# The opening of a fused attention and mixture-of-experts kernel as scheduled events, and row maxima 30 steps ahead of the exponentials in place of 40

## The chip, the cores and the metric

The kernel runs on 1 core of one Trainium2 chip. The metric is the device time of one execution, in microseconds (us); the median of several runs stands for a kernel.

## The reference

The input `x` has 8 batches of 512 rows with 128 features, float32.

    xn = layernorm(x)
    s  = attention(xn)                      # 16 heads of width 8, RoPE on Q and K, causal, then W_O
    t  = xn * rsqrt(mean(xn*xn) + 1e-5) * norm_scale
    w  = top-2 of softmax over 8 experts of (t @ gate_w + gate_b)
    g  = silu(xn + sum over experts of w_e * (swiglu(t @ w1_e + b1_e) @ w2_e + b2_e))
    out = x + s * g

## The kernel before

Every engine walks the same hand-written timeline, in its own instruction order. `timeline()` puts named events at steps `(i, k)`: `i` is a stage from -2 to 9, `k` a step from 0 to 39. In stage `i` from 0 to 7 a step also issues, for batch `i`, one unit of scores with keys on the partitions (`score_keys_by_queries`, L935) and its exponential on ScalarE (L581). Five units make two heads. The exponentials need the negated row maximum of each row, which is folded into the query stack as three bf16 rows. So the row maxima are found first, from scores with queries on the partitions (`score_queries_by_keys`, L966, and `row_maxima`, L786, on VectorE). They run one stage ahead, 40 steps: in stage `i` they belong to batch `i + 1` (L919, L1096). After each half of a batch `msplit` (L801, VectorE) splits the maxima, `mT` transposes them (TensorE, ScalarE), and SyncE writes them to DRAM (`mout`, L397) and reads them into the stack (`min`, L403). TensorE waits for that in steps 0 and 20 (L941).

Before the timeline, each engine has an opening of its own, written out by hand:
- SyncE loads `x` (8 DMAs, L367) and ten small tensors (L372), zeroes the DRAM buffer `sorted_d` (4 DMAs, L377), then stores the normalised rows (L381) and their transposes (L384), batch by batch.
- GpSimd makes constants, then fills both pairs of stacks `ks`, `qs` (L510, L511). Four memsets of 128x4096.
- VectorE takes the row statistics (L694, L697), adds epsilon (L699), finishes the reciprocal root `rs` with one Newton step (L702), normalises 32 tiles (L717), clears the PV bank (L720), scales `gate` once all ten small tensors are in (L722), and finds the second root `rr` (L725).
- TensorE transposes the 32 tiles (L932) into four banks, ScalarE copies them out (L576).

Stage -2 then holds Q, K and RoPE of batch 0, the splitting of Q and K into three bf16 parts (`cut`, L345: sum, rest and low, on GpSimd except for the batches in `CUT_BY_DVE`), the router's logits (64 matmuls, one batch of events, L993), `route` (L748, VectorE: top 2 of 8 experts, ranks by two matmuls, slots; it ends with `routed`, L784), `rowt` (L637, ScalarE scales the rows) and the stack loads (18 DMAs, L431). Logits and ranks lie in the two banks of the row maxima's scores, so the first such score waits for `routed` (L974). Stage -1 holds the row maxima of batch 0, Q, K and cuts of batch 1, and from step 5 the first of 64 indirect DMAs on GpSimd that scatter the rows, each row to the slots of its two experts (L550, one a step). Stage 0 holds the exponentials of batch 0, the rest of the scatters and the scaling of `w1` (L830).

The experts' tiles (72 of 128 rows, three steps of lag) run in stages 1 to 5, 15 slots to a stage (L136). The first weight copy writes over `xall`, the source of the scatters, so ScalarE waits there for all 64 (L655), SyncE before the first tile load (L446). The first tile event is `F` at (1, 0). From (6, 0) on GpSimd gathers results with 64 indirect DMAs (L564), three chunks ahead at most, and VectorE mixes the eight chunks (`mix`, seven parts to a chunk, L886). The loads of a chunk wait for the chunk before (L458).

Of the kernel before, what the change touches and what calls it, by code (L numbers as in the profile page):

```python
# [7 lines left out]
F32 = mybir.dt.float32  # L8
# [8 lines left out]
P = 128  # L17
# [43 lines left out]
CUT_BY_DVE = (2,)  # L61
# [9 lines left out]
def timeline():  # L71
# [13 lines left out]
    for b in range(B):  # L85

# [4 lines left out]
        for c in range(4):  # L91
            put(i, q0 + c, "Q", (b, c))
        for name, k in (("sum", 4), ("hi", 5), ("rest", 7), ("mid", 8), ("low", 10)):
            put(i, q0 + k, name, b)
        put(i, 24 if b == 1 else q0 + 11, "parts", b)
        put(i, 25 if b != 0 else q0 + 12, "stack", (b, 0))
        put(i, 39 if b > 1 else 26 if b == 1 else q0 + 13, "stack", (b, 1))
# [21 lines left out]
    put(-2, 5, "logits", 0)  # L119
    put(-2, 6, "rank", 0)  # L120
    put(-2, 6, "route", 0)
    put(-2, 39, "wload", 0)
    put(-2, 12, "rowt", 0)
    put(-2, 12, "clear", 0)
    put(-2, 14, "e2", 0)
# [42 lines left out]
SLOTS = 15  # L168
SCATTER_FIRST = 34
# [37 lines left out]
def build(nc, x_h, wq_h, wv_h, wo_h, cos_h, sin_h, scale_h, gate_w_h, gate_b_h, w1_h, b1_h, w2_h, b2_h, out_h):  # L207
    ctx = ExitStack()
    with ctx:
# [39 lines left out]
        scale, gate = sb("scale", [P, 1]), sb("gate", [P, E])  # L249
        gate_b = sb("gate_b", [P, E])  # L250
# [10 lines left out]
        LOGIT_BANK, RANK_BANK = S_BANK  # L261
# [75 lines left out]
        def st_bank(b, k):  # L337

            return bank[:, k % 4 if b == B - 1 else ST_BANK[k % 2], :]
# [21 lines left out]
        def _(sp):  # L361
# [12 lines left out]
            sp.wait_ge(zeroed, 1)  # L374
            z_d = sorted_d.rearrange("(p q r) d -> q p (r d)", p=P, q=4)
            for q in range(4):
                sp.dma_start(z_d[q], zero).then_inc(zero_rows, 16)  # L377

            for b in range(B):
                sp.wait_ge(rows_ready, NQ * (b + 1))  # L380
                sp.dma_start(xn_rows[b], xall[:, NQ * b:NQ * (b + 1), :]).then_inc(xn_out, 16)  # L381
            for b in range(B):
                sp.wait_ge(xnT_copied, b + 1)
                sp.dma_start(xnT_d[:, b * S:(b + 1) * S], xnT[:, b * S:(b + 1) * S]).then_inc(xnT_out, 16)  # L384
# [90 lines left out]
        def _(pool):  # L475
# [30 lines left out]
            made(nc.gpsimd.memset(onef, 1.0))  # L506
            assert n_made[0] == CONSTS
# [63 lines left out]
        def _(act):  # L571
            act.wait_ge(r_dve, R_VAR)
            nc.scalar.activation(sq[:, :], va[:, :], ACT.Sqrt).then_inc(sq_done, 1)
            for b in range(B):
                act.wait_ge(xnT_ready, b + 1)
                nc.scalar.copy(xnT[:, b * S:(b + 1) * S], bank[:, b % 4, :]).then_inc(xnT_copied, 1)  # L576
                if b == 3:
                    act.wait_ge(r_dve, R_MS)
                    nc.scalar.activation(sq[:, :], va[:, :], ACT.Sqrt).then_inc(sq_done, 1)
# [575 lines left out]
```

## Time and profile before

| | |
|---|---|
| median of 3 runs | 593.78 us (593.18 to 594.95) |
| the profiled execution | 590.32 us, span 588.5 us |
| TensorE busy | 472.5 us (80%) |
| VectorE busy | 481.4 us (82%) |
| ScalarE busy | 353.0 us (60%) |
| GpSimd busy | 390.0 us (66%) |
| mean granted TensorE clock | 0.925 |

The span is the time from the first to the last instruction. PE is TensorE, PEld its weight loads, DVE VectorE, ACT ScalarE, POOL GpSimd, SPq the DMA issues of SyncE. A busy share is a mean over stages that differ: the opening (to about 60 us), the row maxima alone (to about 98), stage 0 (to about 152), five stages with experts' tiles (158 to 483), and the two last. DMA-issuing instructions of SyncE and ScalarE don't count as busy; the indirect DMAs of GpSimd do.

### The profile page before, as it was taken

How to read it: one execution, taken by the hardware profiler on the slowest of the kernel's cores; microseconds unless marked ns; L12 is line 12 of the kernel's file. 1: busy time of each engine (PE TensorE's matmuls, PEld its weight loads, DVE VectorE, ACT ScalarE, POOL GpSimd, SP SyncE). 2: the span in 40 equal slices, each digit the busy share in tenths (PEclk: the TensorE clock that was granted, in tenths of full speed). 3: DMA queues.
4: the chain of work that ended last, by engine and by line, in shares of the span. 5: the costliest groups of instructions: out<-in, count | busy, mean ns of one | idle time of the engine just before them, and what ended most of it. 6: DMA issues, size and time to landing. Idle time of an engine off the chain costs nothing.

```text
span 588.5 us, 11831 instructions
## 1 busy us (share of the span) xinstructions
PE 472.5 (80%) x3638; PEld 300.8 (51%) x3690; DVE 481.4 (82%) x1775; ACT 353.0 (60%) x679; POOL 390.0 (66%) x511
## 2 busy tenths in 40 slices
PE   0390765977499999989999989989999987877874
PEld 0280211433275666666676666666676654333532
DVE  7938897788587989889897979889897986897563
ACT  0236010564475877686876867686876865555862
POOL 9341387777456967597666867597666867777750
PEclk9985755889799999999999999999999999998997
DMA  9957927316221334206321444206331435454562
GB/s 275 343 196 144 229 90 157 111 52 177 75 74 37 110 92 92 64 25 164 70 74 38 112 85 90 64 26 164 72 72 37 113 90 139 119 163 127 149 172 72
DMA packets 71817, 67.02 MB, mean 114 GB/s; under 512 B 9499, under 2 KB 63387, under 8 KB 69659
## 3 DMA queue, kind: packets, MB, share of 16 engines
q1 hardware_dynamic: 67659, 57.87, 37.4%
q0 software_dynamic: 4096, 8.40, 5.0%
q8 instruction: 30, 0.49, 0.4%
q14 instruction: 32, 0.26, 0.2%
HBM read 37.78 MB, written 28.45 MB: 113 GB/s over the span
## 4 chain that ended last, share of the span: by engine, by line
PE 30%; DVE 28%; POOL 18%; issue 12%; DMA 7%; SPq 2%; ACT 2%; ACTq 0%; DVEq 0%; POOLq 0%
POOL sorted_d L550 11%; DVE bank L795 9%; PE bank L1020 7%; DVE lin L861 4%; PE bank L982 4%; PE bank L1049 4%; PE bank L1092 3%; PE bank L953 3%; PE bank L1080 3%; DVE glu L857 2%; DMA xs<-sorted_d 2%; DVE rowmax L795 2%; DMA xall<-xn_d 2%; PE bank L1070 2%; PE bank L1028 2%
## 5 line engine op out<-in xcount | busy, mean ns | idle before, releaser
L795 DVE CUSTOM_DVE_ANT_0 bank<-bank,mask 128x512 f32<-128x512 f32 (+3 forms) x512 | 240.4, 515 | 41.3 <-PE bank L982 39.8
L600 ACT ACTIVATE probs<-bank 128x512 f32<-128x512 f32 x320 | 188.6, 603 | 96.5 <-PE bank L963 64.1
L982 PE MATMUL bank<-ks,qs 96*128 96x512 bf16 (+3 forms) x512 | 133.1, 323 | 43.6 <-DVE rowmax L795 28.4
L538 POOL TENSOR_SCALAR lin<-lin,xall 128x128 f32<-128x128 f32 x144 | 90.7, 640 | 82.2 <-DVE lin L861 82.2
L953 PE MATMUL bank<-qs,ks 128*128 128x384 bf16 (+3 forms) x460 | 104.3, 297 | 3.6 <-ACT probs L600 2.0
L982 PEld LDWEIGHTS bank<-ks,qs 96*128 96x128 bf16 x512 | 45.7, 102 | 95.9 <-DVE rowmax L795 61.2
L1020 PE MATMUL bank<-probs,vs 128*16 128x512 f32 (+3 forms) x1024 | 84.3, 449 | 2.0 <-ACT probs L600 0.7
L550 POOL DMA_INDIRECT sorted_d<-xall,index x64 | 62.8, 981 | 19.1 <-issue 19.1
L795 DVE DVE_READ_ACCUMULATOR2_ANT rowmax<- 128x1 f32 x512 | 73.0, 143 | 0.0
L661 ACT COPY xall<-weights 128x840 f32 x72 | 64.2, 892 | 7.6 <-DMA sorted_d<-xall,index 6.1
L953 PEld LDWEIGHTS bank<-qs,ks 128*128 128x128 bf16 x512 | 47.7, 99 | 35.0 <-issue 4.7
L522 POOL TENSOR_SCALAR_AFFINE_SELECT probs<-probs 128x384 f32<-128x384 f32 (+1 forms) x120 | 56.0, 498 | 9.5 <-ACT probs L600 9.5
L564 POOL DMA_INDIRECT xall<-y_d,index x48 | 47.6, 993 | 15.1 <-issue 14.2
L542 POOL TENSOR_TENSOR lin<-lin,glu 128x256 f32<-128x256 f32 x72 | 52.5, 730 | 6.0
L1092 PE MATMUL bank<-slot,xall 128*128 128x128 f32 x288 | 47.0, 286 | 9.5 <-issue 4.9
L861 DVE TENSOR_SCALAR lin<-bank,xall 128x128 f32<-128x128 f32 x144 | 52.0, 404 | 0.0
L668 ACT COPY slot<-bank 128x256 f32<-128x256 f32 (+1 forms) x75 | 27.6, 368 | 40.6 <-PE bank L1085 37.5
L1092 PEld LDWEIGHTS bank<-slot,xall 128*128 128x128 f32 x288 | 39.3, 190 | 21.4 <-issue 12.2
L1020 PEld LDWEIGHTS bank<-probs,vs 128*16 128x16 f32 x1024 | 23.8, 97 | 49.7 <-issue 44.7
L1080 PE MATMUL bank<-xall,lin 128*128 128x128 f32 x288 | 45.8, 282 | 0.7
L1028 PE MATMUL bank<-slot,xall 128*128 128x128 f32 x288 | 43.6, 274 | 0.8
L857 DVE TENSOR_SCALAR glu<-bank,xall 128x128 f32<-128x128 f32 x144 | 43.7, 346 | 0.0
(157 smaller groups left out, 718.3 us busy)
## 6 DMA issues: line engine op xcount, KB each, us to landing
parts_d<-parts SPq DMA_DIRECT2D x8, 768.0 KB
ks<-parts_d SPq DMA_DIRECT2D x96, 64.0 KB
sorted_d<-probs SPq DMA_DIRECT2D x4, 1152.0 KB, 8.6
xs<-sorted_d SPq DMA_DIRECT2D x72, 64.0 KB, 2.2
y_d<-slot SPq DMA_DIRECT2D x72, 64.0 KB, 1.5
xall<-in_x SPq DMA_DIRECT2D x16, 256.0 KB, 4.6
xp<-xnT_d SPq DMA_DIRECT2D x14, 256.0 KB, 4.7
qs<-parts_d SPq DMA_DIRECT2D x16, 192.0 KB
```

The costliest lines, as they stand in the source:

```text
L522: nc.gpsimd.affine_select(out=blk, in_=blk, compare_op=ALU.is_ge, fill=0.0, base=0, pattern=[[0, blk.shape[1]], [1, P]], channel_multiplie ...
L538: nc.gpsimd.tensor_scalar(lin[:, a % HBUF, at], lin[:, a % HBUF, at], chosen[:, a % WBUF, LIN_B + c:LIN_B + c + 1], None, ALU.add).then_in ...
L550: nc.gpsimd.indirect_dma_start(out=sorted_d, out_offset=bass.IndirectOffsetOnAxis(ap=index[:, s, t:t + 1], axis=0), in_=xall[:, t, :], in_ ...
L600: nc.scalar.activation(dst, src, ACT.Exp, scale=float(DH) ** -0.5).then_inc(exp_done, 1)
L661: nc.scalar.copy(chosen[:, a % WBUF, :], src).then_inc(weights_chosen, 1)
L795: ins = v.tensor_tensor_reduce(out=scores, in0=scores, in1=mask[:, S - w:S], scale=1.0, scalar=LEAST, op0=ALU.add, op1=ALU.max, accum_out= ...
L861: ins = v.tensor_scalar(lin[:, a % HBUF, P * c:P * (c + 1)], src[:, I + P * c:I + P * (c + 1)], w[:, LIN_LO + c:LIN_LO + c + 1], w[:, LIN_ ...
L953: ins = nc.tensor.matmul(out[:, col:col + w], ks[par][:, h, P * kt:P * (kt + 1)], qs[par][:, h, P * kt:S], start=(n == 0 or not by_pe), st ...
L982: ins = nc.tensor.matmul(out[:, col:col + w], qs[par][0:MROW, h, P * qt:P * (qt + 1)], ks[par][0:MROW, h, 0:w], start=True, stop=True, ski ...
L1020: ins = nc.tensor.matmul(bank[32 * c:32 * c + VC, PV_BANK, P * kt:S], vs[:, kt, HG * g + c, :], probs[:, g % 2, c, PT_AT[kt]:PT_AT[kt] + w ...
L1080: nc.tensor.matmul(dst[:, Y_AT], hid[:, a % HBUF, P * c:P * (c + 1)], w[:, W2_AT + D * c:W2_AT + D * (c + 1)], start=(c == 0), stop=False)
L1092: nc.tensor.matmul(dst[:, P * c:P * (c + 1)], w[:, P * c:P * (c + 1)], slot[:, a % FBUF, X_AT], start=True, stop=True)
```

## The change

The opening becomes events of stage -2, batch by batch. Normalising (`norm`), transposing (`T`), copying (`xnT`), storing (`xnout`) and the logits of one batch follow each other, with the Q matmuls (now apart from their `rope`) of batches 0 and 1 among them. All of batch 1's Q, K and cuts come before `route`; the cuts of batch 0 move to VectorE. The transposes use banks 0, 2 and 3, the logits the PV bank, the ranks bank 1, so the row maxima's scores no longer wait for `routed`; the other scores do. The zeroing DMAs are issued by ScalarE, once the last load of `x` is in. GpSimd fills the second pair of stacks after all rows are normalised. The small `tensor_scalar` operations of the chain become `tensor_tensor` with a constant from two new tiles. VectorE scales `gate` (and so waits for the ten small loads) before it normalises. The 64 scatters start at (-1, 0).

Row maxima lead by `SKEW` = 30 steps; msplit, mT, mout and min move 10 steps later. In the last batch the exponentials get four banks from step 12 (`WIDE`), not from 0. The experts' slots start at (1, 4) and are spread evenly to the end of stage 5.

```diff
+FFN_FIRST = 4
+SKEW = 30
+WIDE = STEPS - SKEW + 2
-CUT_BY_DVE = (2,)
+CUT_BY_DVE = (0, 2)
...
+    for b in range(B):
+        put(-2, 2 * b, "norm", b)
+        put(-2, 2 * b, "T", b)
+        put(-2, 2 * b + 1, "xnT", b)
+        put(-2, 2 * b + 1, "xnout", b)
+        put(-2, 2 * b + 9, "logits", b)
+        put(-2, 21, "xnTout", b)
+    for c in range(4):
+        put(-2, 3 + 2 * c, "Q", (0, c))
+        put(-2, 7 + 2 * c, "rope", (0, c))
+    for name, k in (("sum", 13), ("hi", 14), ("rest", 15), ("mid", 16), ("low", 17), ("parts", 18)):
+        put(-2, k, name, 0)
+    for half in range(2):
+        put(-2, 19, "stack", (0, half))
+        put(-2, 25, "stack", (1, half))
+    put(-2, 15, "ms", 0)
+    put(-2, 18, "rr", 0)
+    put(-2, 18, "clear", 0)
+    for c in range(4):
+        put(-2, 14 + c, "Q", (1, c))
+        put(-2, 19 + c, "rope", (1, c))
+        put(-2, 18 if c < 3 else 22, "rowt", c)
+    for name, k in (("sum", 20), ("hi", 21), ("rest", 22), ("mid", 23), ("low", 24), ("parts", 25)):
+        first(-2, k, name, 1)
+    put(-2, 24, "rank", 0)
+    put(-2, 24, "route", 0)
...
         for f in range(2):
-            k = 20 * (f + 1)
+            k = 20 * (f + 1) + STEPS - SKEW
...
-        m = n - SCATTER_FIRST
-        put(-1 if m < 0 else 0, n + 5 if m < 0 else m, "scatter", n)
+        put(-1, n, "scatter", n)
...
-        i, k = 1 + n // SLOTS, (n % SLOTS) * STEPS // SLOTS
+        i, k = divmod(STEPS + FFN_FIRST + n * (5 * STEPS - FFN_FIRST) // (NF + LAG), STEPS)
...
-        LOGIT_BANK, RANK_BANK = S_BANK
+        T_BANKS, LOGIT_BANK, RANK_BANK = (0, 2, 3), PV_BANK, 1
...
-            return bank[:, k % 4 if b == B - 1 else ST_BANK[k % 2], :]
+            return bank[:, k % 4 if b == B - 1 and k >= WIDE else ST_BANK[k % 2], :]
...
-            for par in range(2):
-                nc.gpsimd.memset(ks[par][:, :, :].bitcast(F32), BF16_ONES).then_inc(stacks_made[par], 1)
-                nc.gpsimd.memset(qs[par][:, :, :].bitcast(F32), 0.0).then_inc(stacks_made[par], 1)
+            nc.gpsimd.memset(ks[0][:, :, :].bitcast(F32), BF16_ONES).then_inc(stacks_made[0], 1)
+            nc.gpsimd.memset(qs[0][:, :, :].bitcast(F32), 0.0).then_inc(stacks_made[0], 1)
...
                     elif name == "clear":
 
+                        pool.wait_ge(rows_ready, NT)
+                        nc.gpsimd.memset(ks[1][:, :, :].bitcast(F32), BF16_ONES).then_inc(stacks_made[1], 1)
+                        nc.gpsimd.memset(qs[1][:, :, :].bitcast(F32), 0.0).then_inc(stacks_made[1], 1)
...
         def _(act):
+            act.wait_ge(x_in[B - 1], 16)
+            act.wait_ge(zeroed, 1)
+            z_d = sorted_d.rearrange("(p q r) d -> q p (r d)", p=P, q=4)
+            for q in range(4):
+                act.dma_start(z_d[q], zero).then_inc(zero_rows, 16)
             act.wait_ge(r_dve, R_VAR)
...
-            link(v.tensor_scalar(va[:, :], mv[:, :, 1], EPS, None, ALU.add))
+            dve.wait_ge(consts_made, CONSTS)
+            link(v.tensor_tensor(va[:, :], mv[:, :, 1], eps[:, :].to_broadcast([P, NT]), ALU.add))
...
             dve.wait_ge(small_in, 16 * SMALL_LOADS)
-            link(v.tensor_scalar(gate[:, :], gate[:, :], scale[:, 0:1], None, ALU.mult))
+            link(v.tensor_tensor(gate[:, :], gate[:, :], scale[:, :].to_broadcast([P, E]), ALU.mult))
...
+                    elif name == "norm":
+                        for t in range(NQ * a, NQ * (a + 1)):
+                            v.tensor_scalar(xall[:, t, :], xall[:, t, :], mv[:, t, 0:1], rs[:, t:t + 1],
+                                            ALU.subtract, ALU.mult).then_inc(rows_ready, 1)
...
-                if -1 <= i < B - 1:
-                    row_maxima(i + 1, k)
+                if 0 <= i * STEPS + k + SKEW < B * STEPS:
+                    row_maxima(*divmod(i * STEPS + k + SKEW, STEPS))
...
+                if b == 0 and k == 0:
+                    pe.wait_ge(routed, 1)
...
-                if b == 0 and k == 0:
-
-                    pe.wait_ge(routed, 1)
-
```

## Rows read from the trace of the kernel before

**Rows 1.** The chain of waits in order of time (start, us, what).

```profile
66.94 2.33 POOL qk L349
69.45 1.18 POOL sorted_d L550
...
82.60 0.96 POOL sorted_d L550
...
154.51 2.23 DMA sorted_d<-xall,index
```

**Rows 2.** Row maxima and stage 0 on VectorE's timeline.

```profile
85.57 0.70 DVE L795 CUSTOM_DVE_ANT_0 bank<-bank,mask 128x512 f32<-128x512 f32 x1
...
93.41 0.70 DVE L795 CUSTOM_DVE_ANT_0 bank<-bank,mask 128x512 f32<-128x512 f32 x1
...
101.53 0.70 DVE L795 CUSTOM_DVE_ANT_0 bank<-bank,mask 128x512 f32<-128x512 f32 x1 [3.26 <-PE bank L982]
...
152.59 0.34 DVE L811 TENSOR_SCALAR msplit<-rowmax 128x32 bf16<-128x32 f32 x1
```

**Rows 3.** Windows, stages 1-5 and 6: us, busy by engine, PEclk, DMA.

```profile
158.50:482.80 324.30, 303.68 (x2506) 215.42 (x2545) 283.60 (x1087) 243.31 (x473) 228.94 (x348) 0.99 0.33 80
482.80:540.00 57.20, 43.79 (x345) 21.70 (x347) 47.68 (x177) 30.96 (x55) 42.92 (x46) 0.94 0.50 134
```

**Rows 4.** Timeline of the opening: start, us, engine and line.

```profile
10.74 0.64 SPq L372 DMA_DIRECT2D b_raw<-in_b_t  x1
...
11.42 3.17 SPq L377 DMA_DIRECT2D sorted_d<-probs  x4
...
13.52 6.30 DVE L699 TENSOR_SCALAR va<-mv 128x32 f32<-128x32 f32 x1
16.27 3.51 POOL L511 MEMSET qs<- 128x4096 f32 x1
...
22.15 8.29 DVE L717 TENSOR_SCALAR xall<-xall,mv,rs 128x128 f32<-128x128 f32 x32
...
34.43 9.54 PE L994 MATMUL bank<-gate,probs 128*128 128x8 f32 x64
...
44.00 0.42 DVE L751 TENSOR_TENSOR glu<-bank,rr 128x256 f32<-128x256 f32 x1 [8.68 <-PE bank L994]
...
59.34 0.18 DVE L784 TENSOR_SCALAR expert<-o_sb 1x72 int32<-1x72 f32 x1
```

**Rows 5.** DMA issues of the opening: KB each, median us to landing.

```profile
b_raw<-in_b_t SPq DMA_DIRECT2D x1, 4.0 KB, 2.8
```

**Rows 6.** The window of the zeroing DMAs, columns as in 3.

```profile
13.40:24.80 11.40, 1.39 (x6) 1.17 (x7) 10.72 (x22) 0.50 (x2) 6.38 (x2) 1.00 0.95 392
```

**Rows 7.** DMA queues in the window 87 to 89 us: packets, MB, share.

```profile
q1 hardware_dynamic: 580, 0.58, 86.9%
q0 software_dynamic: 30, 0.07, 12.1%
```

**Rows 8.** An operation with two inputs in SBUF beside one of GpSimd.

```profile
328.33 2.13 POOL L355 TENSOR_TENSOR parts<-qk,parts 128x1024 bf16<-128x1024 f32 x1
...
329.99 0.76 DVE L871 SCALAR_TENSOR_TENSOR lin<-tanh_g,lin 128x256 f32<-128x256 f32 x1
...
L871 DVE SCALAR_TENSOR_TENSOR lin<-tanh_g,lin x72: 415/420/764, 169.4 to 480.3; 128x256 f32<-128x256 f32 x72
```

**Rows 9.** TensorE's timeline where the experts' tiles start.

```profile
158.69 0.44 PE L1085 MATMUL bank<-ident,xs 128*128 128x128 f32 x1 [7.33 <-ACT xall L661]
```

**Rows 10.** The end: VectorE's mixes of two chunks.

```profile
546.98 0.69 DVE L917 SCALAR_TENSOR_TENSOR xall<-xall 128x512 f32<-128x512 f32 x1
...
553.11 0.75 DVE L901 TENSOR_TENSOR xall<-xall 128x512 f32<-128x512 f32 x1 [2.33 <-DMA xall<-xn_d]
```

**Rows 11.** Splitting a half's maxima (DVE) and reading them back (SPq).

```profile
291.87 0.18 DVE L811 TENSOR_SCALAR msplit<-rowmax 128x32 bf16<-128x32 f32 x1
...
298.57 0.25 SPq L409 DMA_DIRECT2D qs<-m_d  x1
```

More of the change, by code:

```diff
@@ L85, in timeline @@
     for b in range(B):
+        put(-2, 2 * b, "norm", b)
[23 more added lines that the diff above has]
+    put(-2, 24, "route", 0)
+    put(-2, 26, "e2", 0)
+    put(-2, 39, "wload", 0)
+    for b in range(B):
         i = b - 2
@@ L90, in timeline @@
             put(i, q0 - 3, "xq", b)
[L91 to L97, printed above, removed]
+            for c in range(4):
+                put(i, q0 + c, "Q", (b, c))
+                put(i, q0 + c, "rope", (b, c))
+            for name, k in (("sum", 4), ("hi", 5), ("rest", 7), ("mid", 8), ("low", 10)):
+                put(i, q0 + k, name, b)
+            put(i, q0 + 11, "parts", b)
+            put(i, 25, "stack", (b, 0))
+            put(i, 39, "stack", (b, 1))
         for f in range(2):
-            k = 20 * (f + 1)
+            k = 20 * (f + 1) + STEPS - SKEW
             put(b - 1, k, "msplit", (b, f))
@@ L117, in timeline @@
         put(b, 52, "WO", b)
[L119 to L125, printed above, removed]
     put(0, 8, "weigh", 0)
@@ L249, in build @@
         scale, gate = sb("scale", [P, 1]), sb("gate", [P, E])
+        eps, three_halves = sb("eps", [P, 1]), sb("three_halves", [P, 1])
         gate_b = sb("gate_b", [P, E])
@@ L372, in _ @@
                 sp.dma_start(dst, src).then_inc(small_in, 16)
[L374 to L384, printed above, removed]
             for i, k, events in steps():
                 for name, a in events:
-                    if name == "xv":
+                    if name == "xnout":
+                        sp.wait_ge(rows_ready, NQ * (a + 1))
+                        sp.dma_start(xn_rows[a], xall[:, NQ * a:NQ * (a + 1), :]).then_inc(xn_out, 16)
+                    elif name == "xnTout":
+                        sp.wait_ge(xnT_copied, a + 1)
+                        sp.dma_start(xnT_d[:, a * S:(a + 1) * S], xnT[:, a * S:(a + 1) * S]).then_inc(xnT_out, 16)
+                    elif name == "xv":
                         if a == 0:
@@ L605, in _ @@
                 for name, a in events:
-                    if name == "oc":
+                    if name == "xnT":
+                        act.wait_ge(xnT_ready, a + 1)
+                        nc.scalar.copy(xnT[:, a * S:(a + 1) * S], bank[:, T_BANKS[a % 3], :]).then_inc(xnT_copied, 1)
+                    elif name == "ms":
+                        act.wait_ge(r_dve, R_MS)
+                        nc.scalar.activation(sq[:, :], va[:, :], ACT.Sqrt).then_inc(sq_done, 1)
+                    elif name == "oc":
                         b, g = a
@@ L707, in rsqrt @@
                 link(v.tensor_tensor(rt[:, :], rt[:, :], va[:, :], ALU.mult))
[L708 removed]
+                link(v.scalar_tensor_tensor(rt[:, :], rt[:, :], -0.5, three_halves[:, :].to_broadcast([P, NT]), ALU.mult, ALU.add))
                 link(v.tensor_tensor(dst, dst, rt[:, :], ALU.mult))
             rsqrt(rs[:, :], 1)
[L712 to L720 removed]
             dve.wait_ge(small_in, 16 * SMALL_LOADS)
[L723 removed]
+            link(v.tensor_tensor(gate[:, :], gate[:, :], scale[:, :].to_broadcast([P, E]), ALU.mult))
             assert n_r[0] == R_GATE
[L725 to L726 removed]
             def te(ap):
@@ L784, in route @@
                 v.tensor_scalar(expert[:, :], esum[0:1, :], float(E - 1), None, ALU.min).then_inc(routed, 1)
+                v.memset(bank[:, PV_BANK, :], 0.0).then_inc(pv_zeroed, 1)
             def row_maxima(b, k):
@@ L926, in _ @@
             pe.wait_ge(ident_made, 2)
-            for b in range(B):
-                pe.wait_ge(rows_ready, NQ * (b + 1))
-                if b >= 4:
-                    pe.wait_ge(xnT_copied, b - 3)
-                for t in range(NQ):
-                    ins = nc.tensor.transpose(bank[:, b % 4, P * t:P * (t + 1)], xall[:, NQ * b + t, :], ident[:, :])
-                ins.then_inc(xnT_ready, 1)
             def score_keys_by_queries(b, k):
@@ L989, in _ @@
                 for name, a in events:
-                    if name == "logits":
-                        pe.wait_ge(xnT_copied, B)
+                    if name == "T":
+                        pe.wait_ge(rows_ready, NQ * (a + 1))
+                        atleast(pe, xnT_copied, a - 2)
+                        for t in range(NQ):
+                            ins = nc.tensor.transpose(bank[:, T_BANKS[a % 3], P * t:P * (t + 1)], xall[:, NQ * a + t, :], ident[:, :])
+                        ins.then_inc(xnT_ready, 1)
+                    elif name == "logits":
+                        pe.wait_ge(xnT_copied, a + 1)
                         pe.wait_ge(r_dve, R_GATE)
-                        for t in range(NT):
+                        for t in range(NQ * a, NQ * (a + 1)):
                             ins = nc.tensor.matmul(bank[:, LOGIT_BANK, E * t:E * (t + 1)], xnT[:, P * t:P * (t + 1)], gate[:, :],
```

50 lines of the change are left out of this document (20 added, 30 removed).

## The prediction

> **What bounds the kernel now.** I read the chain of waits first, then the timeline where the chain changes its engine, then the windows. The chain leaves the opening on GpSimd: the cut of batch 1 at 66.94, which waited for RoPE operations that stand between row maxima, then 64 scatters from 69.45 to 154.51 [rows 1]. The other engines finish stage 0 at 152.6 and wait [rows 2]. The first tile event on TensorE is at 158.69, released by the weight copy that waited for the last scatter [rows 9]. From there to 482.8 TensorE is busy for 303.68 of 324.3 us, which is 94% [rows 3], so this part is bound by amount of work. So three things count: when the last scatter starts, how much work lies between the first tile and the gathers, and what stage 7 gets. All below is summed against the profiled execution (span 588.5, 590.32 us). The median of the runs is 593.78, which is 1.006 times that, and a result is scaled by it. About 0.3% is what a measurement can tell from no change.
>
> **The opening, up to the normalising.** The addition of epsilon takes 6.30 us for 32 columns and ends with GpSimd's last memset at 19.78 [rows 4]. As `tensor_tensor`, and with two memsets fewer on GpSimd (which then ends near 13.1), it takes some 0.2 us, and is over at 13.7. From its end to the first normalised tile it was 22.15 - 19.82 = 2.33 [rows 4]; three small operations of about 0.22 leave this piece and one comes in, so 1.9: the tiles could start at 15.6. But VectorE now waits for all ten small loads first. The last is issued at 10.74 and lands after 2.8, at 13.5 [rows 4, 5], with the zeroing DMAs behind it on the same queue. Now ScalarE issues those on its own queue from about 10.4, when the last x is in, and their four issues (3.17 on SyncE [rows 4]) end near 13.6, which costs the root nothing. The zeroing takes 11.4 us of all DMA engines [rows 6], 2.85 for each of four DMAs. How two queues share is not seen at this place. The nearest rows are at 87 to 89 us: GpSimd issues a scatter every 1.3 us, and 30 packets of its queue went beside 580 of the other [rows 7], some two packets on each DMA engine in 2 us. So a queue with work can wait for a long turn of the other. Bounds: no delay (13.5), and all four DMAs ahead (13.5 + 11.4 = 24.9). I take two, 5.7: the small loads are in at 19.2 and the tiles start at 19.4.
>
> The Trainium skill (DMA: Bandwidth & Descriptors, Queues, rings and completion order) says that each DMA engine takes turns between rings a whole packet of several descriptors at a time. By it a ring with many tiny descriptors needs more turns than the zeroing has, and the load would end behind nearly all of it. That is rival C.
>
> **From there to `routed`.** Before, it was 44.00 - 22.15 = 21.85 to the first operation of `route` [rows 4]. Now VectorE has, up to `rr`: tiles 8.3, four RoPE 2.7, three cuts at 1.2, the two chains 1.9, and waits of some 4 us for Q, for hi and for mid, in all 20.5. Then comes the RoPE of (1, 0), 0.65, which frees the bank for TensorE's Q (1, 3), 0.9, and behind that 24 of the 64 logits matmuls (9.54 for 64 [rows 4], 3.6 for 24). Sum 25.6: route starts at 45.0. It takes 59.52 - 44.00 = 15.5 [rows 4]. Rest and low of batch 1 now run on GpSimd beside it, 2.13 each. An operation with two inputs in SBUF that met one of these ended at 330.75, 0.29 after GpSimd's, and took 0.76 in place of 0.42 [rows 8]. So each can hold VectorE for up to its 2.13: between 0 and 4.3, I take 3.0, as nearly all of route has two inputs in SBUF. `routed` at 63.5 (59.52 before).
>
> The Trainium skill (SBUF — State Buffer, Who interferes with whom) states that an operation of VectorE with two SBUF inputs waits for one of GpSimd that reads SBUF. Row 329.99 agrees; a change that keeps the small operations out of `tensor_scalar` doesn't escape this, and without it the sum would be 3.0 lower.
>
> Not on the path: the second pair of stacks is filled in 8.7 us of GpSimd from the last tile on, ahead of its cut; the 18 + 18 stack loads and the 8 stores of xnT on SyncE end before the scores that need them; `wload` comes 5 us or more later than before, and is wanted only at step 20 of stage 0. Cover for all of this is route itself; without it some 5 us would show.
>
> **Scatters.** They start at 63.7, with no cut in between, at (154.51 - 82.60) / 56 = 1.284 each [rows 1]. The last starts at 63.7 + 63 x 1.284 = 144.6, was 154.51. The first tile followed 158.69 - 154.51 = 4.18 later [rows 1, 9]: 148.8, a gain of 9.9. Does the rest arrive in time? Row maxima take (93.41 - 85.57) / 10 = 0.784 a step [rows 2]; 30 steps, a split of 0.9 and the clearing of the PV bank (0.5) bring stage 0 to 88.6; stage 0 took 152.6 - 101.5 = 51.1 [rows 2], and four steps more at that rate are 5.1: 144.8. The scatters are late by 4 us, as they were by 6.
>
> **The steady part.** The first tile stands at step 4, so of 200 steps of scores 196 are left beside the same 72 tiles. A step costs TensorE 43.79 / 40 = 1.09 (stage 6, no tiles [rows 3]); four are 4.4 (bounds 0, if the chain between engines rules, and 4 x 324.3 / 200 = 6.5).
>
> **The end.** Ten steps of row maxima, 7.8 us of VectorE, move from ahead of stage 0 into steps 0 to 9 of stage 7. There the mixes form a chain: a chunk's last part frees its buffers, and the load that follows holds the next until 6.1 us after that part's start [rows 10]. After step 10 the row maxima hide in those 6.1 us; only the seven steps up to the end of the mix at 546.98 are stretched, from 547.7 - 540.0 = 7.7 to 7 x 1.43 = 10.0 (stage 6 has 57.2 / 40 a step [rows 3]): 2.3. Bounds 0 and 7.8.
>
> Sum: -9.9 - 4.4 + 2.3 = -12.0. Span 576.5, run 578.3, median 581.7; I say 582.
>
> **The rivals.**
> A is the forecast, 0.45.
> B: the two queues don't hinder each other, for the small loads have most of their way behind them when the zeroing starts. Tiles start 3.8 earlier: 577.9, and 574.9 if route isn't held by the cuts either. For it: only some 1.5 us of small loads are left. 0.24.
> D: the skew gives nothing: four steps are worth 0 and stage 7 pays all 7.8. 4.4 + 5.5 more than A: 591.7. Against it: 94% busy TensorE, and the 6.1 us in each chunk. 0.09, of it 0.04 beyond -0.3%.
> E, the other side: the maxima come back too late. From the split to the issue of the read took 291.87 to 298.57, 6.7, of which 6 are its placing four steps later, and some 2 more to landing [rows 11]. Before, the next 20 steps covered it, now 10: 10 x 324.3 / 200 = 16.2 us in the steady part, 7.8 in stage -1. It decides from a trip of 16.2 us on; 14 halves would have to lose 1 us each to turn -12.0 into slower by over 0.3%. Twice the trip seen gives 14 x 1.2 = 17 more than A, 598. 0.05.
> That the change doesn't do what it says (scatters still start late) is in C and D.
>
> Range: 575 to 589 leaves out D and E. Faster by over 0.3%: A, B, C and half of D, 0.90; within 0.3%: 0.05; slower 0.05.
>
> **What would show it.** Epsilon 0.2 us at 13.5; first tile normalised at 15.6 (B), 19.4 (A) or 25 (C); `route` from about 45, with one or two operations in it of up to 2 us while GpSimd cuts; `routed` near 63.5; 64 scatters without a break, the last near 144.6; first tile event 4.2 later; TensorE 94% busy after it; the gathers from about 471; steps 0 to 7 of stage 7 longer by 2.3. I am wrong if stage 0 ends after the scatters, if the first scores of a half wait for the read of the maxima, or if stages 1 to 5 take over 324 us.

## The result: slower, and where the profile after puts the time

The changed kernel takes 618.95 us (614.51 to 621.66), the kernel before 594.37 beside it: ratio 1.041, 95% interval 1.034 to 1.047. The forecast was 582 us, with a chance of 0.05 for slower, so it missed in sign. The profiled execution took 619.21 us, span 617.5. Runs more than 1.5% above the fastest of their kernel are left out of the ratios and intervals below, but not of the medians, and the traces of e4 (591.48 us) and e11 (585.44) are of such runs.

The opening first. Timeline of the kernel after, to the first normalised tiles (start us, us, engine, line; a bracket tells the idle time before and its releaser):

```profile
10.97 3.25 ACTq L598 DMA_DIRECT2D sorted_d<-probs  x4
11.35 0.64 SPq L396 DMA_DIRECT2D b_raw<-in_b_t  x1
...
14.13 0.19 DVE L727 TENSOR_TENSOR va<-mv,eps 128x32 f32<-128x32 f32 x1
14.25 1.28 ACT L600 ACT_TABLE_LOAD   x1 [14.25 <-issue]
...
25.17 0.17 DVE L741 TENSOR_TENSOR gate<-gate,scale 128x8 f32<-128x8 f32 x1 [8.04 <-DMA b_raw<-in_b_t]
25.38 1.88 DVE L836 TENSOR_SCALAR xall<-xall,mv,rs 128x128 f32<-128x128 f32 x7
...
52.64 0.42 DVE L766 TENSOR_TENSOR glu<-bank,rr 128x256 f32<-128x256 f32 x1 [4.23 <-PE bank L1019]
53.10 2.30 DVE L767 TENSOR_TENSOR glu<-glu,gate_b 128x256 f32<-128x256 f32 x1
55.43 0.42 DVE L758 TENSOR_REDUCE slot<-glu 128x32 f32<-128x256 f32 x1
55.89 0.42 DVE L759 TENSOR_TENSOR lin<-glu,slot 128x256 f32<-128x256 f32 x1
56.35 2.33 DVE L760 TENSOR_TENSOR lin<-lin,slot 128x256 f32<-128x256 f32 x1
...
52.99 2.12 POOL L376 TENSOR_TENSOR qk<-qk,parts 128x1024 f32<-128x1024 f32 x1 [2.15 <-ACT parts L656]
56.27 2.12 POOL L379 TENSOR_TENSOR parts<-qk,parts 128x1024 bf16<-128x1024 f32 x1 [1.16 <-ACT parts L659]
```

The epsilon addition fell from 6.30 [rows 4] to 0.19 us. But the last small load, issued at 11.35, came in at 25.1: VectorE stood still for 8.04 us, and the first tile is normalised at 25.38, later than the 22.15 of before. That is rival C in full. In `route`, two operations with both inputs in SBUF took 2.30 and 2.33 us for 0.42, each while GpSimd ran a cut. The first scatter is at 72.26.

The chain of waits where the experts begin (start, us, what):

```profile
154.13 6.87 DMA sorted_d<-xall,index
...
161.94 0.90 ACT xall L688
...
162.93 0.45 PE bank L1110
```

So the last scatter starts 0.4 us sooner than before, its transfer takes 4.6 us longer (6.87 against 2.23 [rows 1]) and lands 4.3 us later, and the first tile event is at 162.93, was 158.69 [rows 9]. Meanwhile SyncE's queue holds the stack loads of batch 2, issued from 150.81 to 154.28; before, they came behind the last scatter, at 157.69. In e8 (below) they stand behind it again, and it takes 2.23; no run tries this by itself.

Even so the exponentials are level: each of 320 steps has one, and in the table below the 61st, that of (1, 20), starts at 194.6 after and 194.7 before. The loss is behind it. The windows from there to the exponential of (6, 0), before and then after, columns as in [rows 3]:

```profile
194.70:483.60 288.90, 270.21 (x2245) 191.88 (x2281) 256.38 (x987) 217.85 (x426) 207.74 (x318) 1.00 0.34 82
```

```profile
194.60:506.70 312.10, 276.21 (x2274) 199.05 (x2308) 268.54 (x1001) 221.66 (x427) 210.74 (x323) 0.98 0.31 77
```

This stretch grew by 23.2 us, of the 26.9 that the last exponential is late; from (6, 0) to the end of the kernel it is 110.8 us, was 104.9. The work is nearly the same (2308 weight loads of TensorE against 2281), but TensorE is busy for 88% of the stretch, not 94%. The waits in the stretch 165 to 500 of after name something that was small before, 2.3 us in the last line here:

```profile
PEld bank L1110 <- DMA xs<-sorted_d: 10.8, 7, 3.0
PE bank L1110 <- DMA xs<-sorted_d: 9.2, 6, 2.8
...
PEld bank L1085 <- DMA xs<-sorted_d: 2.3, 3, 1.4
```

TensorE waits for `xs`, the gathered tokens of an expert's tile. SyncE loads them `XLOAD_AHEAD` = 5 steps ahead of the tile. A late load shows twice, once as a wait of the weight load and once of its matmul, so TensorE lost about 11 us by it, half of the 23.2.

### The profile page after: what moved, and what is told of

The parts are those of the page before. It is cut to its first block, busy times and chain, and to the rows that moved or that the text cites. A ratio compares the mean times of both kernels' runs of the same rounds, so it can differ in the third digit from the quotient of the medians.

```text
span 617.5 us, 11845 instructions
## 1 busy us (share of the span) xinstructions
PE 474.4 (77%) x3638; PEld 306.3 (50%) x3690; DVE 491.4 (80%) x1778; ACT 355.3 (58%) x679; POOL 383.7 (62%) x510
## 4 chain that ended last, share of the span: by engine, by line
PE 27%; POOL 21%; DVE 19%; DMA 16%; issue 9%; SPq 5%; ACT 2%; ACTq 0%; DVEq 0%; another core or an unknown queue 0%; POOLq 0%
POOL sorted_d L572 10%; DMA xs<-sorted_d 7%; PE bank L1045 6%; DVE bank L811 5%; PE bank L1001 4%; PE bank L1074 3%; SPq L449 3%; DMA parts_d<-parts 3%; POOL lin L560 3%; DMA b_raw<-in_b_t 2%; PE bank L976 2%; DVE lin L890 2%; DMA xall<-xn_d 2%; PE bank L1117 2%; PE bank L1105 2%
## 5 line engine op out<-in xcount | busy, mean ns | idle before, releaser
L1045 PE MATMUL bank<-probs,vs 128*16 128x512 f32 (+3 forms) x1024 | 87.7, 461 | 3.9 <-POOL probs L541 2.2
L572 POOL DMA_INDIRECT sorted_d<-xall,index x64 | 63.6, 994 | 33.1 <-issue 19.2
L1117 PE MATMUL bank<-slot,xall 128*128 128x128 f32 x288 | 47.2, 287 | 8.0 <-issue 4.0
L1045 PEld LDWEIGHTS bank<-probs,vs 128*16 128x16 f32 x1024 | 26.2, 99 | 50.2 <-issue 44.9
L1117 PEld LDWEIGHTS bank<-slot,xall 128*128 128x128 f32 x288 | 41.0, 194 | 19.1 <-issue 11.4
L1105 PEld LDWEIGHTS bank<-xall,lin 128*128 128x128 f32 x288 | 38.5, 193 | 17.6 <-issue 15.8
L1053 PE MATMUL bank<-slot,xall 128*128 128x128 f32 x288 | 45.0, 280 | 1.2 <-issue 0.4
```

What stands on the lines that cost most here:

```text
L572: nc.gpsimd.indirect_dma_start(out=sorted_d, out_offset=bass.IndirectOffsetOnAxis(ap=index[:, s, t:t + 1], axis=0), in_=xall[:, t, :], in_ ...
L1045: ins = nc.tensor.matmul(bank[32 * c:32 * c + VC, PV_BANK, P * kt:S], vs[:, kt, HG * g + c, :], probs[:, g % 2, c, PT_AT[kt]:PT_AT[kt] + w ...
L1105: nc.tensor.matmul(dst[:, Y_AT], hid[:, a % HBUF, P * c:P * (c + 1)], w[:, W2_AT + D * c:W2_AT + D * (c + 1)], start=(c == 0), stop=False)
L1117: nc.tensor.matmul(dst[:, P * c:P * (c + 1)], w[:, P * c:P * (c + 1)], slot[:, a % FBUF, X_AT], start=True, stop=True)
```

## The experiments

Times in this table are medians; the ratio is to the kernel before in the same job. (1, 0) and the stretch from (1, 20) to (6, 0) are between starts of exponentials in the trace. "xs" is TensorE's wait for `xs` in that stretch, matmuls and weight loads added, so about twice the time lost. The kernel before had medians of 594.33 beside e1 to e4, 596.88 beside e5 to e8, 594.03 beside e9 to e12 and 592.57 beside e13 to e16: between rows of different groups the ratios tell more than the medians.

| kernel | us | ratio, 95% interval | (1, 0) at | stretch | xs |
|---|---|---|---|---|---|
| before | 594.37 | 1 | 158.5 | 288.9 | 3.9 |
| after | 618.95 | 1.041 (1.034 to 1.047) | 153.1 | 312.1 | 20.0 |
| e1 after, old slots | 594.45 | 1.003 (0.999 to 1.008) | 154.1 | 289.6 | 1.2 |
| e2 after, lead 40 | 615.06 | 1.038 (1.029 to 1.046) | 151.7 | 312.9 | 22.9 |
| e3 after, zeroing behind small loads | 614.95 | 1.028 (1.017 to 1.038) | 147.4 | 317.2 | 23.8 |
| e4 after, old slots, lead 40 | 589.15 | 0.985 (0.975 to 0.994) | 153.4 | 290.8 | 8.2 |
| e5 after, xs 8 steps ahead | 603.83 | 1.017 (1.007 to 1.027) | 152.6 | 301.5 | 0 |
| e6 after, regular slots moved by 4 | 630.85 | 1.064 (1.053 to 1.075) | 152.6 | 319.1 | 50.1 |
| e7 the same, moved by 2 | 628.47 | 1.060 (1.048 to 1.072) | 156.1 | 315.9 | 38.8 |
| e8 e4 with e3 | 586.69 | 0.987 (0.977 to 0.997) | 151.8 | 288.5 | 3.3 |
| e9 e6, xs 8 ahead | 595.64 | 1.004 (1.000 to 1.008) | 151.6 | 289.2 | 0 |
| e10 before, new slots | 613.9 | 1.036 (1.029 to 1.043) | 153.4 | 314.6 | 22.1 |
| e11 e8, xs 8 ahead | 578.48 | 0.976 (0.969 to 0.982) | 153.0 | 286.6 | 0 |
| e12 e8, cuts of batch 1 late, on VectorE | 587.34 | 0.989 (0.984 to 0.994) | 151.5 | 291.2 | 5.5 |
| e13 before, xs 8 ahead | 590.71 | 0.998 (0.993 to 1.002) | 158.8 | 286.5 | 0 |
| e14 e11, new slots | 592.89 | 1.003 (0.999 to 1.006) | 149.6 | 297.4 | 0 |
| e15 e11, lead 30 | 587.97 | 0.992 (0.988 to 0.996) | 151.8 | 288.8 | 0 |
| e16 e7, xs 8 ahead | 600.16 | 1.016 (1.009 to 1.024) | 150.3 | 293.0 | 0 |

### Which part of the change costs: e1, e2, e4, e10

```diff
 e1, e4
-i, k = divmod(STEPS + FFN_FIRST + n * (5 * STEPS - FFN_FIRST) // (NF + LAG), STEPS)
+i, k = 1 + n // SLOTS, (n % SLOTS) * STEPS // SLOTS
 e2, e4
-SKEW = 30
-WIDE = STEPS - SKEW + 2
+SKEW = 40
+WIDE = 0
```

e1: 

> The changed kernel with the experts' slots placed as before: 15 to a stage from step 0, the same places in each stage. In the changed kernel the exponentials stand level with the old ones at step (1, 20) and are 23 us behind at (6, 0). Theory S (slots): the even spread drifts against the five-step units and the fixed events, and costs those 23 us; then this run is at 594 to 599 us, and each stage takes about 66 us again. Theory K (skew): the maxima that lead by only 30 steps put their split, transposition and DMA round trip beside other events; then this run stays at 614 to 620 us.

e2: 

> The changed kernel with the row maxima 40 steps ahead again, and four banks for the last batch from step 0; the slots keep their even spread. Theory K (skew): 590 to 597 us, stages of about 66 us. Theory S (slots): the steady part stays 20 us or more slower, 612 to 620 us, with at most 4 us from the last stage.

e4: 

> The changed kernel with both undone, skew 40 and slots as before, so that only the new opening is left. If S and K hold the whole loss: 592 to 597 us, for the opening alone starts its last scatter at 154.13 where it was 154.51. If the loss comes from something else in the new order (RoPE apart from Q, the banks), it stays above 605 us.

With the slots of before the time fell by 24.5 us (e1: theory S). With the lead of 40 steps alone it fell by 3.9 (e2: against theory K), and the intervals of the two ratios overlap. So the slots carry the loss. e4 against e1 says what the shorter lead costs where the slots are those of before: 5.3 us by the medians, 1.9% (11 us) by the ratios, whose intervals don't meet. The new opening alone (e4) is 1.5% faster than before (0.6 to 2.5%), and faster than either of its two forecasts.

e10 puts the new slot formula, and nothing else, into the kernel before.

> The kernel before, with nothing of the change but the slots of the expert tiles spread over stages 1 to 5 (begun at step 4, 2.61 steps apart). Theory S (the slots alone make the change slower): 594 and some 22 to 26 us, as the kernel after lost against the same kernel with the slots of before (618.95 against 594.45): 614 to 622, with a wait for xs of 15 to 30 us. If the cost comes only together with the new opening or the shorter lead of the row maxima: 594 to 605.

It took 613.9, with 22.1 us of waits for `xs`: the slots alone do it, whatever the opening and the lead.

### What the slots do: e5, e6, e7, e9

```diff
 e5, e9
-XLOAD_AHEAD = 5
+XLOAD_AHEAD = 8
 e6, e9
-i, k = divmod(STEPS + FFN_FIRST + n * (5 * STEPS - FFN_FIRST) // (NF + LAG), STEPS)
+i, k = divmod(STEPS + FFN_FIRST + n * 8 // 3, STEPS)
 e7
+i, k = divmod(STEPS + 2 + n * 8 // 3, STEPS)
```

e5: 

> The kernel after, with each load of gathered tokens (xs from sorted_d) issued 8 steps ahead of its expert tile in place of 5; the slots stay spread as the change has them. Known so far: with the slots of before the time is 594.5, with the spread slots 615 to 619; from step (1,20) to (6,0) the trace shows 289.6 against 312.1 us. Theory X (the spread slots put the loads behind waits on SyncE's queue, so that expert tiles start late; TensorE waits 20.0 us for xs in the stretch 165 to 500, in before 3.9): the wait goes below 6 us and the time comes back by 8 to 20 us, 599 to 611. Theory P (the slots meet the fixed events of a stage, stacks and the first attention products, at bad steps, whatever the loads do): within 3 us of 617, 614 to 622. Theory R (slots closer together, 2.61 steps in place of 2.67): also no gain from this edit.

e6: 

> The kernel after, with the slots again 15 to a stage (8 steps for 3 slots, as before the change), but begun at step 4 of stage 1 in place of step 0, as the change begins them. The pattern is then the same in each stage, and moved by 4 steps against the stacks and the attention products. Theory R (rate or drift): the stretch (1,20) to (6,0) comes back to some 290 us and the time to 594 to 599, with 1 to 3 us for the later end. Theory P (phase): each stage loses some 3 to 5 us as on average in after, stretch 303 to 315, time 608 to 622, with the same excess at the same steps in each stage. Theory X (loads at waits): as P, with TensorE's wait for xs at 15 to 25 us.

e7: 

> As the run with slots moved by 4 steps, but moved by 2 steps: 8 steps for 3 slots, begun at step 2 of stage 1. Theory R: 594 to 598, no different from the move by 4. Theory P: another time than the move by 4 by more than 3 us, anywhere from 594 to 625, since other slots meet the fixed steps (three slots repeat every 8 steps, so a move by 2 is the one furthest from both no move and a move by 8 of those between). Theory X: the wait for xs in the stretch 165 to 500 goes with the time, 1 us for 1 us within a factor of two.

e9: 

> The run with slots moved by 4 steps (630.85 us, TensorE's waits for xs in the stretch 165 to 500 together 50.1 us), with each load of gathered tokens issued 8 steps ahead in place of 5. Theory X (the move puts the loads behind waiting instructions on SyncE's queue, at steps 25 and 39 of each stage; the tile then starts late): the waits for xs go below 8 us and the time comes back by 22 to 36 us, to 595 to 609. Theory P (the tiles meet the stage's own events at bad steps, and the loads are only a sign of it): it stays above 620. Theory X with P for the rest: between, and above the 603.8 that the spread slots left with the same edit.

e6 and e7 have the same pattern in each stage, as before, and the same distance between slots. They only begin 4 or 2 steps later, and are the slowest of all, e6 slower than any theory had it. That rejects theory R. They differ by 2.4 us only, so theory P's test by two phases didn't come out as it said, and neither did theory X's: TensorE's waits (50.1 and 38.8) are much further apart than the times. Earlier loads won back 15.1 us in e5 and 35.2 in e9, as theory X had it. In e5 that is about half of what the slots cost: the stretch falls from 312.1 to 301.5, and with the slots of before (e1) it is 289.6.

SyncE's timeline in e6 and then TensorE's shows one of the waits:

```profile
270.92 1.18 SPq L449 DMA_DIRECT2D qs<-parts_d  x3
272.45 2.00 SPq L449 DMA_DIRECT2D ks<-parts_d  x6
274.50 0.35 SPq L467 DMA_DIRECT2D xs<-sorted_d  x1
...
278.02 0.22 PE L1107 MATMUL bank<-xall,ones 128*128 128x128 bf16 x1
281.14 0.33 PE L1110 MATMUL bank<-ident,xs 128*128 128x128 f32 x1 [2.90 <-DMA xs<-sorted_d]
```

The tile's load stands in the same step as the nine stack loads, behind them on SyncE (which first waited for the split parts) and behind their 768 KB on the DMA engines. The view of the tile `xs` for this one load gives its landing, and who waited:

```profile
  PEld bank L1110: 3.1, 1
  PE bank L1110: 2.9, 1
...
DMA to landing us min/median/max: 6.6/6.6/6.6
```

The median over the whole stretch is 2.7. Stack loads stand at steps 25 and 39 of each stage, and nothing says so in the formula of the slots. Loads 5 steps ahead of slots 0, 2, 5, 8, ... fall on steps 24 and 27, 37 and 0: never on 25, 26 or 39. Moved by 4 they fall on 25 and 39, moved by 2 on 26 and 39, nine loads in stages 1 to 5 in either case. Each trace has nine waiting tiles, and they are these nine (in e6 the 11th, 16th, 26th, 31st and so on to the 71st of 72); e6:

```profile
PEld bank L1110 <- DMA xs<-sorted_d: 26.1, 9, 4.1
PE bank L1110 <- DMA xs<-sorted_d: 24.0, 9, 3.9
```

The spread slots put five loads on these steps, in each stage at other places. In the trace of after all five tiles wait, and two whose load stands one step behind them, at step 0. With the load 8 steps ahead the trace of e9 has the same order on SyncE (257.82 the stack loads, 261.68 the tile's), and TensorE's next tile has no wait, since what it needs came earlier:

```profile
257.82 1.32 SPq L449 DMA_DIRECT2D qs<-parts_d  x3
259.19 2.44 SPq L449 DMA_DIRECT2D ks<-parts_d  x6
261.68 0.35 SPq L467 DMA_DIRECT2D xs<-sorted_d  x1
...
264.90 0.28 PE L1110 MATMUL bank<-ident,xs 128*128 128x128 f32 x1
```

The wait costs more than its length. Windows of e6 at a wait of 3.91 us (us, PE busy, clock, DMA share, GB/s), then matmuls of one shape ahead of it and behind it:

```profile
204.00:208.00 4.00, 3.19 (x26) 1.00 0.71 134
208.00:212.00 4.00, 0.69 (x2) 0.91 0.45 91
212.00:216.00 4.00, 4.00 (x31) 0.67 0.14 37
216.00:220.00 4.00, 4.00 (x40) 1.00 0.17 47
```

```profile
203.38 0.61 PE L1053 MATMUL bank<-slot,xall 128*128 128x128 f32 x4
...
211.31 0.48 PE L1110 MATMUL bank<-ident,xs 128*128 128x128 f32 x1 [3.91 <-DMA xs<-sorted_d]
...
212.43 1.06 PE L1053 MATMUL bank<-slot,xall 128*128 128x128 f32 x4
```

Four matmuls took 1.06 us in place of 0.61: TensorE went on at the lower of its two clock levels (1.2 GHz for 2.4) for 3.4 us, which the granted clocks of 0.91 and 0.67 show. After the wait of 2.90 it did not, and four such matmuls took 0.61. In the whole stretch the granted clock of e6 is at the lower level for 20.5 us, that of e9 never. Over the stretch e6 and e9 have the same matmuls (2298 and 2299), and TensorE is busy 10.0 us longer in e6:

```profile
192.40:511.50 319.10, 282.20 (x2298) 199.69 (x2298) 263.65 (x993) 221.51 (x429) 211.82 (x324) 0.97 0.32 75
```

```profile
184.80:474.00 289.20, 272.24 (x2299) 194.86 (x2298) 261.86 (x994) 221.04 (x429) 212.08 (x324) 1.00 0.33 82
```

Of the 29.9 us between the two stretches a third is thus slower matmuls. The rest is idle time; the matmuls' waits for `xs` are 24.0 in e6 and none in e9, so some 4 us of them are won back elsewhere. Even so e9 is no faster than before, though its (1, 20) comes 9.9 us sooner and its stretch is as long: behind (6, 0) it takes 120.2 us to the end, the kernel before 104.9. Its tiles end four steps later; what the 15 us are was not looked into.

### What is left of the slots' cost: e14, e16

e14 is e11 (below) with the spread slots, e16 is e7 with the loads 8 steps ahead.

e14: 

> The run with the opening mended and early loads (578.48 us), with the slots spread as in the change. Theory D (the drift of the slots through the stage, or their phase, costs some 8 to 12 us by itself, loads early or not): 586 to 591, with the stretch (1,20) to (6,0) at 295 to 302 us in place of 286.6. Against D (the 8 us of before came from the shorter lead together with the slots): 577 to 582, stretch 285 to 290.

e16: 

> The run with slots moved by 2 steps (628.47 us, waits for xs 41.8 us), with the loads 8 steps ahead. Theory X: waits below 8 us and 595 to 604. Of the rest: if a phase of 2 steps is bad by itself, the stretch (1,20) to (6,0) stays at 295 to 302 as with the spread slots; if it is the drift that costs there, this run, which has none, comes to 286 to 291, as the move by 4 did (289.2).

No tile waits for `xs` in either, yet e14 is 14.4 us over e11 (ratios 1.003 and 0.976), its stretch 297.4 against 286.6. So theory D holds, with a time 1.9 us above its range: the spread slots cost by themselves, about as much as by their late loads. e16's stretch of 293.0 lies between the two numbers that were to tell drift from phase, so they are not told apart. One thing differs that can be read: the GLU product of VectorE, two inputs in SBUF, 66 to 68 times in the stretch. In the groups by form its mean is 462 ns before and 633 in e16:

```profile
L900 DVE SCALAR_TENSOR_TENSOR lin<-tanh_g,lin 128x256 f32<-128x256 f32 x67 | 42.4, 633 | 0.0
```

It is 488 in e9, 554 in after, 486 in e14. That is 12 us more of VectorE than before in e16, and two in e14. That it is what lengthens e16's stretch was not tested, and e14's remaining loss stays open.

### The lead of the row maxima: e15

> The run with the opening mended and early loads (578.48 us), with row maxima 30 steps ahead in place of 40. By the pair without these mends (594.45 against 589.15) the shorter lead costs 5 us: 582 to 586, lost after step (6,20). If the prediction's step were right (four steps less at the head): 572 to 576.

587.97 against 578.48: the shorter lead costs 9.5 us here, more than expected, and 5.3 between e1 and e4; by the ratios it is 1.6 and 1.9%. The traces show 1.8 (e15 against e11) and 1.6 us (e1 against e4) of it between (6, 0) and the last exponential, about the 2.3 of the forecast. Nothing was won for it ahead of stage 1: (1, 0) is at 151.8 and 153.0, and at 154.1 and 153.4. The traces show why. In the view of the tile `qs` of after, among those who waited for the read of the maxima:

```profile
  PEld bank L976: 8.7, 2
```

The longer of the two, 6.7 us, is at 101.8, where stage 0 begins. All nine kernels with a lead of 30 have such a wait there, of 6.0 to 13.0 us; with a lead of 40 the longest is 1.8. So the ten steps of row maxima (7.8 us) that stage 0 no longer stands behind go to the maxima's trip through DRAM. The GLU product's mean rises too, 461 to 553 ns, some 6 us of VectorE in the stretch; it is 458 to 463 wherever lead and slots are those of before. The rest of the 9.5 is not located: e11's trace is 7 us longer than its median.

### The opening: e3, e8, e12

```diff
 e3, e8
-act.wait_ge(x_in[B - 1], 16)
+act.wait_ge(small_in, 16 * SMALL_LOADS)
 e12
-CUT_BY_DVE = (0, 2)
+CUT_BY_DVE = (0, 1, 2)
-put(-2, 25, "stack", (1, half))
+put(-1, 25 + half, "stack", (1, half))
-    for name, k in (("sum", 20), ("hi", 21), ("rest", 22), ("mid", 23), ("low", 24), ("parts", 25)):
-        first(-2, k, name, 1)
+    for name, k in (("sum", 5), ("hi", 6), ("rest", 8), ("mid", 9), ("low", 11), ("parts", 24)):
+        put(-1, k, name, 1)
```

e3: 

> The changed kernel, but ScalarE issues the four zeroing DMAs only when all ten small loads are in. VectorE waited 8.04 us for the last small load before it normalised. Theory Q (the zeroing on a second queue goes ahead of the small loads): that wait falls to under 1 us, the first scatter starts 7 to 8 us earlier, and the time falls to about 611 us. Rival: the steady part takes the gain back, since it is bound by order and not by its start; then 616 to 620 us with the first tile event still 7 us earlier. Second rival: the small loads are late for another reason (the x loads ahead of them); then the wait stays at 8 us.

e8: 

> The opening of the change with the slots of before, row maxima 40 steps ahead, and the four zeroing transfers of ScalarE's queue behind the small loads in place of behind the last token load. Slots and skew as before left 589.15 with the zeroing ahead. If the opening bounds the start of stage 1 by the routing's end (theory O: the zeroing held the small loads 8.0 us; step (1,0) came 5.7 us sooner when it was mended in the kernel after), then 582 to 586, (1,0) at 147 to 149. If what is won ahead of stage 1 is lost again inside the stages (theory L, as was seen with the spread slots, where 5.7 us became 2.1 by (6,0)): 587 to 590, with the stretch (1,20) to (6,0) longer than 290.8.

With the zeroing behind the small loads, the timeline of e3:

```profile
13.88 0.19 DVE L727 TENSOR_TENSOR va<-mv,eps 128x32 f32<-128x32 f32 x1
18.81 0.35 DVE L733 RECIPROCAL rs<-sq 128x32 f32<-128x32 f32 x1 [4.74 <-ACT sq L600]
...
20.10 0.17 DVE L741 TENSOR_TENSOR gate<-gate,scale 128x8 f32<-128x8 f32 x1
20.30 3.94 DVE L836 TENSOR_SCALAR xall<-xall,mv,rs 128x128 f32<-128x128 f32 x15
```

The small loads are in at 14.0, so the tiles start 5.1 us sooner, not the 7 to 8 that were expected. Now ScalarE's root is what is late, by 4.74: it stands behind the four DMA issues on its own queue, which wait for the small loads. (1, 0) is 5.7 sooner. In the trace 2.1 of it are left at (6, 0): the stretch, with 23.8 us of waits for `xs`, took back the rest. With the slots of before it is worth 2.5 by the medians (e4 to e8) and nothing by the ratios (0.985 and 0.987); (1, 0) is at 151.8, later than theory O had it, and the stretch is no longer than in e4, against theory L.

The traces show a part of why. The first tile of e8 is normalised 4.7 us sooner than that of e4, but `route` starts only 1.7 sooner (47.27 and 48.99). Between the two the same 112 matmuls keep TensorE busy for 23.62 us in e8 and for 20.67 in e4, at a mean granted clock of 0.87 and 0.96. With one and the same opening this piece is 27.3 us in after and 24.1 in e1, with the same two clocks. What decides between the two no run shows.

e12: 

> The run with the opening mended, with the cuts and stacks of batch 1 put behind the routing (stage of the first row maxima, steps 5 to 26, where the kernel before has its own) and made by VectorE in place of GpSimd. Theory W (two operations of the routing, 2.30 and 2.33 us for 0.42, are held because GpSimd's cut of batch 1 runs beside them): both take 0.42, so the routing is 3.8 us shorter, the first scatter comes at 62.5 to 63.5 in place of 66.88, and the time is 583 to 586 if half or more of it reaches the end, 586 to 588 if it is lost on the way. Against W (their own length, or TensorE's or DMA traffic beside them): they stay at 2.3 and the first scatter at 66 to 67.

The two operations of `route` that took 2.30 and 2.33 in e8 as in after take 0.42 again (line numbers are higher by one), and the first scatter is at 63.09, in e8 at 66.88. First e8, then e12:

```profile
47.72 2.30 DVE L768 TENSOR_TENSOR glu<-glu,gate_b 128x256 f32<-128x256 f32 x1
...
50.97 2.33 DVE L761 TENSOR_TENSOR lin<-lin,slot 128x256 f32<-128x256 f32 x1
```

```profile
47.71 0.42 DVE L768 TENSOR_TENSOR glu<-glu,gate_b 128x256 f32<-128x256 f32 x1
...
49.09 0.42 DVE L761 TENSOR_TENSOR lin<-lin,slot 128x256 f32<-128x256 f32 x1
```

So theory W is shown: the cuts of GpSimd cost the routing 3.8 us. In e1 the two cuts start at 51.77 and 55.05, and there two other operations with both inputs in SBUF are held, from 51.78 for 2.40 and from 55.13 for 2.33. They reach no end, though: the last scatter is at 147.52, in e8 at 147.83. Between them the scatters' issues, 0.96 us most often, took up to 1.88:

```profile
67.10 1.88 POOL L573 DMA_INDIRECT sorted_d<-xall,index  x1 [0.30 <-issue]
```

After the first, eight took over 1.0, in sum 4.7 us more than 0.96 each; in e8 it is five, with 1.1 more. What stretches them was not tried.

### The best version: e11, e13

e11: 

> The run with the opening mended (slots as before, row maxima 40 steps ahead, small loads ahead of the zeroing; 586.69 us) with the loads of gathered tokens 8 steps ahead in place of 5. There the waits for xs are 3.3 us in the stretch 165 to 500. Theory X: nearly nothing to win, 583 to 587.5. If an earlier load helps in another way than by these waits (or costs, by buffers taken earlier): outside 582 to 589.

e13: 

> The kernel before, with nothing changed but the loads of gathered tokens, 8 steps ahead in place of 5. Its waits for xs are 3.9 us in the stretch 165 to 500. If an early load is worth what it was with the mended opening (586.69 to 578.48): 585 to 588. If it is worth only the waits that the trace shows: 590 to 594.

e11 (new opening, small loads ahead of the zeroing, old slots, lead 40, loads 8 ahead) takes 578.48 us, 2.4% less than before (interval 1.8 to 3.1%) and 40 us less than the change by the medians. e13 shows that early loads alone are worth at most 0.7% in the kernel before. They removed 3.9 us of waits and 2.4 of the stretch. In e11 they gave 8.2 on e8 by the medians and 1.1% by the ratios, which puts it outside the 583 to 587.5 of theory X. Part of it may be scatter: the intervals of the two ratios overlap, and the traces show 1.9 in the stretch. The rest is not explained.

## Why the prediction was wrong, step by step

- **The steady part** is the step that failed. It said "four are 4.4 (bounds 0 ...)", on the ground that TensorE is busy for 94% and the part "bound by amount of work". Measured: +23.2 from (1, 20) to (6, 0). The span is 41.0 us over the forecast's 576.5; from the first tile to (6, 0) it is 343.8, was 324.9, which with the 4.4 makes 23.3 of the 41.0. The edit was costed as work removed from the head; that it moves 72 tiles against events that stay, and their loads with them to other places on SyncE, was not costed at all. About half of the cost is TensorE's waits for late loads and the lower clock behind some of them (e5, e9); the other half (e14 against e11: 10.8 us of the stretch) has no cause shown. The bounds admitted no loss. 94% was true of an arrangement, not of the work.
- **The small loads.** Bounds 13.5 and 24.9, 19.2 taken; measured 25.1, rival C. The Trainium skill (DMA: Bandwidth & Descriptors, Queues, rings and completion order) has rings take turns by packets; from that the text worked out that the load ends behind nearly all of the zeroing. The 8.04 us wait agrees with it. It was weighed at 0.17 and should have led.
- **From there to `route`.** 25.6 after the tiles' start was forecast; 52.64 - 25.38 = 27.3, and 24.1 in e1, which has the same opening. That the forecast lies between the two is luck.
- **The cuts beside `route`.** 3.0 taken of 0 to 4.3; 3.8 measured twice (after, and e8 against e12). The Trainium skill (SBUF — State Buffer, Who interferes with whom) says that a VectorE operation with two SBUF inputs contends with a GpSimd operation that reads SBUF. The traces agree: 2.30 us with GpSimd's cut beside it, 0.42 without.
- **Scatters.** 64 without a break, at 1.30 each for 1.284: the last at 154.13 for 144.6. Of these 9.5 us the small loads are 6.0 (25.38 for 19.4), route's start 1.7 more, the cuts 0.8, the pitch 1.0. The first tile event came 8.8 later than the last scatter, not 4.2, as the last transfer took 6.87 us. It is 14.1 us later than forecast, the second largest part of the 41.0.
- **The start of stage 0.** 24.9 us after `routed` was forecast, with the split of the maxima in it but not their trip through DRAM. Measured: 30.5 (71.96 to 102.5), of which TensorE waited 6.7 for that trip.
- **The end.** +2.3 forecast; 1.6 and 1.8 in the traces for the lead, up to the last exponential. From (6, 0) to the end after takes 5.9 us more than before. The whole lead costs 5.3 to 9.5 us by the medians (e1 and e4, e11 and e15), 3.9 where the slots are spread (e2), not 2.3.
- **Rival E** had the sign right by the wrong mechanism. TensorE's weight loads waited for the maxima (`qs<-m_d`) twice, 8.7 us in all, and both times ahead of the steady part, where E had most of the halves lose. Its numbers gave 598, and e2 shows the lead at 3.9 of the 24.6.
- The text named its own tests, and two of the three happened: stages 1 to 5 over 324 us (343.8), and first scores of a half that wait for the read of the maxima (6.7 us at 101.8).
- The 0.3% that a measurement was to tell from no change rested on three runs: 25 of the kernel before, beside e13 to e16, lie between 587.67 and 597.32.

## What to carry to other kernels

A high busy share in a steady part says how full the present arrangement is; before moving a periodic series of work, list on each queue what the moved steps issue, and at which steps other events issue bulk transfers. That accounts here for about half of what the move cost. A small load issued right behind bulk ones needs a lead that covers their issue and landing (here 3.6 us behind their issues and 6.6 us to its own landing, 5 steps being about 8), or a place ahead of them. A shorter lead is no gain where the round trip that it has to cover then stands open. And when an opening gets faster, look whether the start of the next part is set by something else: 3.8 us of routing were worth nothing at the end, and neither were tiles that start 4.7 us sooner, as far as these runs can tell.

## What the runs showed of the hardware

- Two queues with work: ten small loads, the last of 4 KB, landed only after 13.7 us (11.35 to 25.1) with 4.7 MB of zeroing issued on a second queue at 10.97 to 14.2; with the zeroing behind them the same load took 3.0.
- A wait of 3.91 us on TensorE was followed by 3.4 us at the lower clock, a wait of 2.90 was not.
- One and the same opening ran with TensorE's granted clock at 0.87 (after) and at 0.96 (e1) between the first tile and `route`: 23.8 and 20.7 us of busy TensorE for the same 112 matmuls.
- ScalarE's table load of 1.28 us started at 14.25, right behind its four DMA issues, so its first root was late by it: VectorE waited 1.55 us.
- An indirect DMA's issue on GpSimd, 0.96 us as a rule, took up to 1.88.
